# ScalarE copies a group's attention output one beat later, behind the next exponential

### Which function is being tuned?

```python
def ref(hidden_states, encoder_hidden_states, scorer_logits, ...):
    residual = hidden_states
    x = layer_norm(hidden_states, ln1_g, ln1_b)
    q, k, v = jnp.split(x @ c_attn_w + c_attn_b, 3, axis=-1)
    a = _attn_core(split_heads(q), split_heads(k), split_heads(v), causal_bool=True)
    hidden_states = merge_heads(a) @ attn_proj_w + attn_proj_b + residual
    residual = hidden_states
    x = layer_norm(hidden_states, lnx_g, lnx_b)
    q = x @ q_attn_w + q_attn_b
    k, v = jnp.split(encoder_hidden_states @ x_kv_w + x_kv_b, 2, axis=-1)
    a = _attn_core(split_heads(q), split_heads(k), split_heads(v),
                   extra_bias=scorer_logits, tril_diag2_additive=True)
    hidden_states = residual + merge_heads(a) @ x_proj_w + x_proj_b
    x = layer_norm(hidden_states, ln2_g, ln2_b)
    h = jax.nn.gelu(x @ fc_w + fc_b, approximate=True)
    return hidden_states + (h @ mlp_proj_w + mlp_proj_b)
```

### What was edited?

A new item `OC` is set in beat 8 of a group, behind that beat's `S`. ScalarE makes the copy there, instead of at the last `PV` item in beat 7. ScalarE's order was: exponential of beat 7, copy, its dense items of beat 7, exponential of beat 8. It becomes: exponential of beat 7, dense items of beat 7, exponential of beat 8, copy. The orders of the other engines, the wait of the copy for `pv_done` and the wait of the transpose for `o_copied` are as before.

```diff
--- before.py
+++ after.py
@@ -81,8 +81,8 @@
 GT = GH * TILES
 BEATS = NG * GT
 LEAD = GT + 6
-PV_AT, ON_AT, MT_AFTER = {4: (0, 1), 7: (2, 3)}, 10, 2
-BEAT = ("M", "S", "PV", "MT", "ON", "plan")
+PV_AT, OC_AT, ON_AT, MT_AFTER = {4: (0, 1), 7: (2, 3)}, 8, 10, 2
+BEAT = ("M", "S", "OC", "PV", "MT", "ON", "plan")
 MAX_BANKS, EXP_BANKS = 3, 2
 
 
@@ -203,6 +203,8 @@
                 elif what == "PV" and beat % GT in PV_AT:
                     for kb in PV_AT[beat % GT]:
                         yield from fixed("PV", beat - beat % GT - GT, kb)
+                elif what == "OC" and beat % GT == OC_AT:
+                    yield from fixed("OC", beat - GT)
                 elif what == "MT" and (beat + LEAD) % GT == MT_AFTER - 1:
                     yield from fixed("MT", beat + LEAD - GT)
                 elif what == "ON" and beat % GT == ON_AT:
@@ -214,7 +216,7 @@
 
 def is_dense(name):
 
-    return name not in ("M", "S", "PV", "R1", "R2", "R3", "L1", "u", "G", "y", "ma", "dR", "dq1", "dk1", "dq2", "dk2")
+    return name not in ("M", "S", "OC", "PV", "R1", "R2", "R3", "L1", "u", "G", "y", "ma", "dR", "dq1", "dk1", "dq2", "dk2")
 
 
 
@@ -730,7 +732,7 @@
                         act.wait_ge(scores_made, at.n * BEATS + part + 1)
                         nc.scalar.activation(probs[:, head % (2 * GH), c0:c0 + w], scores[:, part % EXP_BANKS, 0:w],
                                              ACT.Exp, scale=SCALE).then_inc(exp_done, 1)
-                    elif name == "PV" and part == TB - 1:
+                    elif name == "OC":
                         act.wait_ge(pv_done, at.n * NG + g + 1)
                         nc.scalar.copy(o_turn[:], pv_out[:]).then_inc(o_copied, 1)
                     elif name in ("t1", "tx", "t2"):
```

### Where does the old version spend its time?

One profiled execution on the slowest core, in us unless ns is written; L12 is line 12 of the kernel. 1 busy time (PEld: TensorE's weight loads), 2 busy tenths in 40 slices (PEclk: granted clock), 3 DMA queues, 4 the chain that ended last, 5 costly groups with the idle time before them and its releaser, 6 DMA issues.

```text
span 1181.9 us, 20170 instructions
## 1 busy us (share of the span) xinstructions
PE 1050.8 (89%) x7104; PEld 631.7 (53%) x7104; DVE 795.3 (67%) x1898; ACT 605.6 (51%) x1154; POOL 447.1 (38%) x818
## 2 busy tenths in 40 slices
PE   5677889898899999998899999999899997898877
PEld 2244545464566545674466645674466644564545
DVE  3557657877866877667867777767876777565223
ACT  1135445556654575446654565545654574456422
POOL 5213434535443523435344533435342424224120
PEclk9778989999999999999999999999999999999989
DMA  6893376372344536262254536263253411400000
GB/s 179 102 147 67 90 124 95 54 99 31 60 63 70 72 56 91 38 92 46 53 71 69 73 50 97 38 87 51 47 77 64 61 54 37 60 15 2 9 9 18
DMA packets 58007, 77.28 MB, mean 65 GB/s; under 512 B 11813, under 2 KB 32373, under 8 KB 57846
## 3 DMA queue, kind: packets, MB, share of 16 engines
q1 hardware_dynamic: 57908, 76.00, 41.0%
HBM read 17.45 MB, written 4.19 MB: 18 GB/s over the span
## 4 chain that ended last, share of the span: by engine, by line
PE 61%; DVE 13%; ACT 10%; issue 5%; DMA 5%; SPq 3%; POOL 2%; DVEq 0%; POOLq 0%; ACTq 0%
PE dense L564 17%; PE dense L558 14%; PE pv_out L638 11%; PE scores L624 8%; DVE row_max L842 5%; PE max_scores L604 5%; PE dense L552 3%; DMA k_stack<-parts_k 3%; PE max_scores L607 3%; SPq L523 2%; ACT probs L731 2%; ACT inner L757 2%; DVE rest_k L875 1%; ACT parts_q L753 1%; DVE max_parts L851 1%
## 5 line engine op out<-in xcount | busy, mean ns | idle before, releaser
L731 ACT ACTIVATE probs<-scores 128x512 f32<-128x512 f32 (+3 forms) x768 | 381.0, 530 | 313.9 <-PE scores L624 310.0
L842 DVE TENSOR_REDUCE row_max<-max_scores 128x1 f32<-128x512 f32 (+6 forms) x1024 | 443.9, 481 | 125.3 <-PE max_scores L607 123.6
L1010 POOL TENSOR_SCALAR_AFFINE_SELECT probs<-probs 128x256 f32<-128x256 f32 x512 | 217.9, 444 | 487.1 <-ACT probs L731 486.0
L624 PE MATMUL scores<-q_stack,k_stack 101*128 101x512 bf16 (+6 forms) x1024 | 269.5, 305 | 32.5 <-ACT probs L731 23.2
L604 PE MATMUL max_scores<-k_stack,q_stack 99*128 99x384 bf16 (+5 forms) x768 | 215.3, 281 | 21.8 <-DVE row_max L842 15.4
L607 PE MATMUL max_scores<-k_stack,q_stack 127*128 127x128 bf16 (+2 forms) x1024 | 185.8, 222 | 0.0
L638 PE MATMUL pv_out<-probs,v_ones 128*32 128x512 f32 (+6 forms) x2048 | 167.2, 444 | 0.0
L564 PE MATMUL dense<-mlp_w,inner 128*128 128x256 f32 x512 | 124.0, 389 | 10.0 <-DVE rest_k L875 4.5
L624 PEld LDWEIGHTS scores<-q_stack,k_stack 101*128 101x128 bf16 x1024 | 89.2, 98 | 79.4 <-ACT probs L731 44.4
L607 PEld LDWEIGHTS max_scores<-k_stack,q_stack 127*128 127x128 bf16 x1024 | 92.4, 100 | 69.5 <-issue 37.1
L604 PEld LDWEIGHTS max_scores<-k_stack,q_stack 99*128 99x128 bf16 x768 | 75.9, 99 | 96.7 <-issue 46.3
(11 more groups left out here) (86 smaller groups left out, 1202.3 us busy)
## 6 DMA issues: line engine op xcount, KB each, us to landing
q_stack<-parts_q SPq DMA_DIRECT2D x192, 128.0 KB
k_stack<-parts_k SPq DMA_DIRECT2D x192, 128.0 KB, 6.3
x_in<-in_x SPq DMA_DIRECT2D x8, 512.0 KB, 8.7
x_in<-in_ctx SPq DMA_DIRECT2D x8, 512.0 KB, 9.2
hidden<-in_x SPq DMA_DIRECT2D x8, 512.0 KB, 6.2
out_y<-hidden SPq DMA_DIRECT2D x32, 128.0 KB, 1.7
k_stack<-inner SPq DMA_DIRECT2D x6, 208.0 KB
q_stack<-max_rows SPq DMA_DIRECT2D x64, 8.0 KB
```

The lines of the kernel that those rows point to most:

```text
L624: last = pe.matmul(scores[:, part % EXP_BANKS, c0:c0 + w], keys[0:KALL, head, kb * P:(kb + 1) * P], queries[0:KALL, head, q0:T], start=Tru ...
L731: nc.scalar.activation(probs[:, head % (2 * GH), c0:c0 + w], scores[:, part % EXP_BANKS, 0:w], ACT.Exp, scale=SCALE).then_inc(exp_done, 1)
L842: last = nc.vector.tensor_reduce(row_max[:, g % 2, c:c + 1], max_scores[:, part % MAX_BANKS, c0:c0 + W[q]], AX.X, ALU.max)
L1010: nc.gpsimd.affine_select(out=v, in_=v, compare_op=ALU.is_ge, fill=0.0, base=q0 - kb * P + LAST[at.kind], pattern=[[0, 2], [1, P]], channe ...
```

### How fast was the old version?

| | |
|---|---|
| median of 3 runs | 1188.54 us (1183.14 to 1189.95) |
| span of the profiled execution | 1181.9 us |
| TensorE matmul (PE) busy | 1050.8 us, 89% |
| VectorE (DVE) busy | 795.3 us, 67% |
| ScalarE (ACT) busy | 605.6 us, 51% |
| GpSimd (POOL) busy | 447.1 us, 38% |
| mean granted TensorE clock | 0.973 |

### Faster or slower?

The kernel needs nearly the same time, 0.33% more.

The changed kernel takes 1189.4 us (median of 13 runs, 1187.52 to 1193.35); the kernel before, timed beside it, 1184.0 us (13 runs, 1183.04 to 1189.95). The ratio is 1.0033, 95% interval 1.0021 to 1.0045: 3.9 us slower (0.0033 x 1184), interval 2.5 to 5.3. The ratio is not the quotient of the two medians. These lie 5.4 us apart because the times of the kernel before fall into two bunches, seven from 1183.04 to 1184.00 and six from 1186.10 to 1189.95, and the median is the last of the lower bunch. The profiled execution took 1190.28 us with a span of 1188.6.

The account below looks back on a forecast made before the run. The prediction took TensorE as the limit in the attention beats. Terms of +3.2 and -0.8 us sum to +2.4 us on 1188.5 us; it expected 1190.5 us, range 1184 to 1197.

Parts of the forecast that it names:

- the change is small and more likely a loss: Whole kernel: terms sum to +2.4 us on 1188.5 us; chance of slower 0.14, of faster by over 0.5% 0.12.
- within 0.5%: Whole kernel: time stays within 0.5% of before, given chance 0.74.
- the transpose starts 0.4 us late in one group of each self-attention: Second self-attention group by beats: moved copy ends near 669.73, transpose about 0.4 us late; eight groups, +3.2 us.
- in another group (the last by the beats, the third by output) ScalarE is behind: Exponential 0.58 us earlier, transpose then waits for the copy; some 0.1 us left, eight times, -0.8 us.
- The strongest way to a faster kernel: Most of 32 score-matmul waits are backlogs; ten to fifteen exponentials keep 0.58 us: about 1181 us; over 0.5% faster, 0.12.

### Why was the prediction right in the sum and wrong in its terms?

The change costs 3.9 us (ratio 1.0033, interval 1.0021 to 1.0045). The largest part of it that the trace shows at the same places in each sequence, and that an edit takes away, is the wait of six transposes, one in the third group of each self-attention from the third sequence on, for the copy that now comes behind the exponential: 0.39 us each, not made up at any later wait, 2.3 us in all. With the copy moved in those groups alone the kernel took 1188.36 us beside 1185.08 (ratio 1.0028), of which these waits explain 2.3 of 3.3 us; with all copies moved and only those transposes put one beat (one of the 48 steps of an attention) later it took 1186.6 us (ratio 1.0010), 2.7 us less than the changed kernel; the same later transpose in the kernel before gained nothing that can be measured (ratio 0.9993).

- **That the change is small and more likely a loss** held: a sum of +2.4 us and "within 0.5%" as the likeliest outcome were forecast. That the forecast of 1190.5 us came within 1.1 us of the 1189.4 measured is luck. It starts from 1188.5 us, the median of three times, where 13 times gave 1184.0, and with the sum it would be 1190.9.
- **The forecast that the transpose starts 0.4 us late in one group of each self-attention** (the second by the beats, the first by whose output is copied), eight times, +3.2 us. The size was right, 0.40 us from the trace, and so was the reading: TensorE followed so closely behind the exponential that the copy came too late. The step that failed is multiplying it by eight, as if nothing later took it back. TensorE waits 0.56 us for VectorE's row maximum six microseconds later; that wait shrinks to 0.32 and with two smaller gains takes the delay back. With the copy moved in these groups alone the kernel took 1183.66 us beside 1183.79 (ratio 1.0002, interval 0.9990 to 1.0013). The term is 0 as far as that can be measured.
- **The forecast that in another group (the last by the beats, the third by output) ScalarE is behind, so that the exponential comes 0.58 us earlier and 0.1 us is left, eight times, -0.8 us.** Wrong in sign. The rows showed copy, `inner`, square and exponential back to back, and I took each to wait for the one in front. `inner` waited for TensorE's product: without the copy ScalarE stands idle for 0.43 us in its place, the exponential comes no earlier, the score matmul waits 0.79 us as before, and the transpose behind it is 0.39 us later. Six such groups, +2.3 us. So the terms, forecast as +3.2 and -0.8, were 0 and +2.3. The two errors nearly cancel, and that the sum has the right sign and size is luck.
- **The strongest way to a faster kernel**, each earlier exponential keeping 0.58 us, did not come: score matmuls waited for exponentials 23.2 us in 32 places before and after.
- **Missed:** waits of the end (four transposes in the last two attentions, about 1.0 us in the trace), and a race between VectorE and GpSimd, which cost 0.27 us in two places of the profiled execution. Near 942 us a cast of VectorE took 2.22 us among GpSimd's masks where it had taken 0.76, and that cost 1.45 us. None of the three was there before.

Not settled is how the rest of the 3.9 us divides. The parts don't add up to the whole: with every copy moved but those of the six groups the kernel was 3.8 us slower (ratio 1.0032), and 3.7 us with the last four attentions left out too (ratio 1.0031), though the waits account for 1.3 and 0.2 us. With the cross-attentions' copies alone moved it was 1.9 us (ratio 1.0016). The profiles of the first two have 0.6 and 1.5 us from that race, and 3.0 us each from two short stretches near 219 and 236 us with TensorE mostly at the lower clock (granted clock 0.57 in the first and 0.67 to 0.70 in the second, where the kernel before had 1.00). So has the profile of the kernel with the third groups' copies alone moved. The profile before has none, but it is one execution, and its kernel's own times spread over 6.9 us. The same kernel with nothing but a transpose put later, and every copy in front, has one near 220 us (1.6 us) at a ratio of 0.9993. So a late copy is not needed for such a stretch. A small shift of the work may bring them, or they fell there by chance; no run tells these two apart. The rival, that exponentials behind the moved copy cost the time, finds nothing in the traces: score matmuls waited for exponentials 23.2 us in 32 places before, and 23.4 and 23.5 us in 33 places in the two kernels that were 3.8 and 3.7 us slower. With the copy in front and an extra one behind, five of 12 runs took 1184.80 us or less, as before, and six took over 1189 at a lower mean clock, which is not explained.

### What carries over to other kernels?

Operations that follow each other without a gap on an engine need not be a backlog: moving the first out of the way gains only if the second's other input is already there, so look up when it is. What is put behind another operation also hands its own result over later; set that against the time when its reader gets to it. And before multiplying a delay by its count, follow the delayed engine to its next wait: if it is longer than the delay, and what ends it comes no later than before, the term is zero.

### What did the runs show of the hardware?

A race of nanoseconds between VectorE and GpSimd. The GELU product on VectorE has two operands in SBUF, and GpSimd's mask of `probs` starts 0.01 us behind it. Before, VectorE takes 1.21 us and the mask 1.47:

```profile
718.69 1.21 DVE L921 SCALAR_TENSOR_TENSOR inner<-normed,inner 128x1024 f32<-128x1024 f32 x1
718.70 1.47 POOL L1010 TENSOR_SCALAR_AFFINE_SELECT probs<-probs 128x256 f32<-128x256 f32 x1
```

After, the mask takes 0.41 and VectorE 1.48:

```profile
721.89 1.48 DVE L923 SCALAR_TENSOR_TENSOR inner<-normed,inner 128x1024 f32<-128x1024 f32 x1
721.90 0.41 POOL L1012 TENSOR_SCALAR_AFFINE_SELECT probs<-probs 128x256 f32<-128x256 f32 x1
```

The same place recurs six times in each of the 11 traces. VectorE is the slow one in none of six before, in three after, and in six with the third self groups' copies alone moved. TensorE loses 0.27 to 0.30 us at a slow one, since the next maximum is late, but nothing at the sixth place, near 988 us. The start stamps do not tell who wins: GpSimd's came 0 to 9 ns behind VectorE's where VectorE was quick, and from 6 ns ahead to 6 ns behind where it was slow. Near 942 us a cast of VectorE took 0.76 us before, and 2.22 among four masks after, each time with a start 0.44 us ahead of the first mask; TensorE lost 1.45 us.

```profile
941.07 0.76 DVE L879 CAST parts_k<-rest_k 128x512 bf16<-128x512 f32 x1
```

```profile
944.95 2.22 DVE L881 CAST parts_k<-rest_k 128x512 bf16<-128x512 f32 x1
```

The Trainium skill, "SBUF — State Buffer", section "Terms", says that VectorE and GpSimd share a pair of SBUF ports as an exclusive lock, held for a whole instruction, and that the loser waits in full rather than sharing it; the trace agrees at the recurring place, with 1.06 us more for the mask or 0.27 for VectorE, never something between, and both done within 1.48 us either way.

So two kernels that differ elsewhere can differ by 0.27 us at such a place, and the same program's times spread by 0.6%. A matmul-by-matmul comparison of two traces of the same order told losses of 0.39 us from this scatter where medians could not.
